# A Gram product per sample in column strips and row halves, in place of one 128-wide product per four samples

### Which function is being tuned?

```python
e = jnp.stack([tbl_0[ids[:, 0]], ..., tbl_31[ids[:, 31]]], axis=1)   # 2048 x 32 x 64
gram = jnp.einsum('bnd,bmd->bnm', e, e)
rows, cols = jnp.triu_indices(32, k=1)
z = gram[:, rows, cols]                                              # 2048 x 496
h = jnp.concatenate([z, dense_ctx], axis=1)                          # 2048 x 512
h = jnp.maximum(h @ W_top1 + b_top1, 0.0)                            # 512 -> 512
h = jnp.maximum(h @ W_top2 + b_top2, 0.0)                            # 512 -> 256
y = h @ W_top3                                                       # 256 -> 1
```

### What was edited?

Each sample now has a Gram product of its own: `emb_t` of 64 dimensions by 32 fields is both the stationary and the moving operand. The product of sample i of four writes the 32 partitions from 32 i on, a column strip of the array; the halves of a super tile lie on partitions 0 to 63 and 64 to 127, two row halves of the array. Only wanted cells are computed. A super tile has two batches of 128 samples where it had eight of 32, placed in the first two of the eight slots between which the other work of a step is spread. A batch is evicted by one copy and one masked copy, each 128 partitions by 512 numbers as before. `folded` shrinks to a quarter, so the tables loaded at the start are staged in other buffers, and one conversion of ids on ScalarE gets a wait of its own.

```diff
+SLOTS = 8
+GRAM_BATCHES = 2
+GRAM_IN_SLOT = (0, 1)
+BATCH_Q = QUADS // GRAM_BATCHES
...
-        folded = sb("folded", [P, 2, QUAD, HALF, QUADS], fp32)
+        folded = sb("folded", [P, 2, HALF, QUADS], fp32)
...
-        gram_ps = ps("gram_ps", [P, 2, TILES, BATCH_Q // TILES, 2, QUAD * HALF], fp32)
+        gram_ps = ps("gram_ps", [P, GRAM_BATCHES, TILES, BATCH_Q // TILES, FIELDS], fp32)
...
             def gram_batch(s, k):
                 pe.wait_ge(second_copied, GRAM_EMPTY + GRAM_BATCHES * s + k - 1)
-                for u in range(BATCH_Q):
-                    quad = BATCH_Q * k + u
-                    t, q = u % TILES, (BATCH_Q * k + u) // TILES
-                    e = emb_t[DIM * t:DIM * (t + 1), QUAD * q:QUAD * (q + 1), :]
-                    last = nc.tensor.matmul(gram_ps[:, k % 2, t, u // TILES].rearrange("p h ij -> p (h ij)"),
-                                            e.rearrange("p b f -> p (b f)"),
-                                            e.rearrange("p b (h j) -> p h b j", h=2),
-                                            start=True, stop=True)
+                pe.sem_inc(grams_begun, 1)
+                for u in range(BATCH_Q // TILES):
+                    for i in range(QUAD):
+                        for t in range(TILES):
+                            e = emb_t[DIM * t:DIM * (t + 1), QUAD * (BATCH_Q // TILES * k + u) + i, :]
+                            last = nc.tensor.matmul(gram_ps[FIELDS * i:FIELDS * (i + 1), k, t, u, :], e, e,
+                                                    start=True, stop=True)
                 last.then_inc(gram_ready, 1)
...
-                for k in range(GRAM_BATCHES):
+                for k in range(SLOTS):
...
-                    gram_batch(s, k)
+                    if k in GRAM_IN_SLOT:
+                        gram_batch(s, GRAM_IN_SLOT.index(k))
...
+                else:
+                    act.wait_ge(onehot_ready, UNITS * (s - 1) - (UNITS - FIRST_UNITS) + PIECES[piece][1])
...
+            def copy_first(s, k, parity):
+                act.wait_ge(gram_ready, GRAM_BATCHES * s + k + 1)
+                nc.scalar.copy(folded[:, parity, :, BATCH_Q * k:BATCH_Q * (k + 1)].rearrange("p j (q t) -> p j q t", t=TILES),
+                               gram_ps[:, k, :, :, 0:HALF].rearrange("p t q j -> p j q t")).then_inc(first_copied, 1)
...
+            def fold_second(s, k, parity):
+
+                dve.wait_ge(first_copied, GRAM_BATCHES * s + k + 1)
+                dve.sem_inc(folds_begun, 1)
+                nc.vector.copy_predicated(
+                    folded[:, parity, :, BATCH_Q * k:BATCH_Q * (k + 1)].rearrange("p j (q t) -> p j q t", t=TILES),
+                    second_sb[:].unsqueeze(2).unsqueeze(2).to_broadcast([P, HALF, BATCH_Q // TILES, TILES]),
+                    gram_ps[:, k, :, :, HALF:FIELDS].rearrange("p t q j -> p j q t")).then_inc(second_copied, 1)
```

More of the change, by code:

```diff
@@ L17 @@
 WARM_FIRST, WARM_NEXT, WARM_LAST = 40, 10, 32
-BATCH_Q = 8
-GRAM_BATCHES = QUADS // BATCH_Q
+SLOTS = 8
+GRAM_BATCHES = 2
+GRAM_IN_SLOT = (0, 1)
+BATCH_Q = QUADS // GRAM_BATCHES
 GROUP_F = 4
@@ L49 @@
 assert [u for units in TURN_UNITS + GRAM_UNITS for u in units] == list(range(UNITS))
-GRAM_UNITS += [[]] * (GRAM_BATCHES - len(GRAM_UNITS))
+GRAM_UNITS += [[]] * (SLOTS - len(GRAM_UNITS))
 READY_MADE = 3
-assert READY_MADE < RING and READY_MADE <= PIECES[0][1] and not any(GRAM_UNITS[GRAM_BATCHES - READY_MADE + 1:])
-CONVERT_BEFORE = range(GRAM_BATCHES - len(PIECES), GRAM_BATCHES)
+assert READY_MADE < RING and READY_MADE <= PIECES[0][1] and not any(GRAM_UNITS[SLOTS - READY_MADE + 1:])
+CONVERT_BEFORE = range(SLOTS - len(PIECES), SLOTS)
 assert not any(GRAM_UNITS[CONVERT_BEFORE[0] + 2:])
@@ L86, in slot_meaning @@
     assert sorted(rows.ravel()) == list(range(HIDDEN1))
-    return rows, np.tile(second, (QUAD, QUAD))
+    return rows, np.tile(second, (QUAD, 1))
 def build(nc, ids, tables, dense, w1, b1, w2, b2, w3, identity, second, looked_ids, first_rows, out):
@@ L119, in build @@
         ident_sb = sb("ident_sb", [P, P], fp32)
-        second_sb = sb("second_sb", [P, QUAD * HALF], i32)
+        second_sb = sb("second_sb", [P, HALF], i32)
         split_sb = sb("split_sb", [TP, SPAN_AT[-1], PARTS, DIM], bf16)
@@ L125, in build @@
         onehot = sb("onehot", [TP, RING, SPAN_MAX, SUPER], bf16)
[L127 to L131, removed]
+        spare = [(8, emb_t[0:TP].rearrange("p b f -> p (b f)")), (1, h2[0:TP].rearrange("p o b -> p (o b)")),
+                 (3, folded[0:TP].rearrange("p h j q -> p (h j q)")),
+                 (3, rows[0:TP, 1, 0:UNITS].rearrange("p u t d -> p (u t d)")),
+                 (1, pairs[0:TP, 1].rearrange("p i j q -> p (i j q)"))]
+        whole = []
+        for many, flat in spare:
+            first = len(whole)
+            for u in range(first, min(first + many, UNITS)):
+                whole.append(flat[:, (SPAN_AT[u] - SPAN_AT[first]) * DIM:(SPAN_AT[u + 1] - SPAN_AT[first]) * DIM])
         residue = [h1[0:TP].rearrange("p o b -> p (o b)"), pairs[0:TP, 0].rearrange("p i j q -> p (i j q)")]
         turn_ps = ps("turn_ps", [P, 2, GROUP_F, P], fp32)
-        gram_ps = ps("gram_ps", [P, 2, TILES, BATCH_Q // TILES, 2, QUAD * HALF], fp32)
+        gram_ps = ps("gram_ps", [P, GRAM_BATCHES, TILES, BATCH_Q // TILES, FIELDS], fp32)
         mlp_ps = ps("mlp_ps", [P, 2, 2, SUPER], fp32)
@@ L174, in build @@
         folds_begun = sem("folds_begun")
+        grams_begun = sem("grams_begun")
         block = ctx.enter_context(nc.Block())
@@ L181, in move_cells @@
             return engine.dma_start(pairs[FIELDS * jq:FIELDS * (jq + 1), parity, i],
-                                    folded[FIELDS * i:FIELDS * (i + 1), parity, i, CHUNKS * jq:CHUNKS * (jq + 1), :])
+                                    folded[FIELDS * i:FIELDS * (i + 1), parity, CHUNKS * jq:CHUNKS * (jq + 1), :])
         @block.sync
@@ L342, in stay_warm @@
                 for _ in range(products):
-                    nc.tensor.transpose(gram_ps[:, 0, 0].rearrange("p u h ij -> p (u h ij)")[:, 0:P], ident_sb[:], ident_sb[:])
+                    nc.tensor.transpose(gram_ps[:, 0, 0].rearrange("p q n -> p (q n)")[:, 0:P], ident_sb[:], ident_sb[:])
             def step(s, parity, turn, mlp=True, ahead=True):
@@ L441, in step @@
                         convert(s + 2, CONVERT_BEFORE.index(k))
-                    act.wait_ge(gram_ready, GRAM_BATCHES * s + k + 1)
-                    nc.scalar.copy(folded[:, parity, :, :, BATCH_Q * k:BATCH_Q * (k + 1)].rearrange("p i j (q t) -> p (i j) q t", t=TILES),
-                                   gram_ps[:, k % 2, :, :, 0, :].rearrange("p t q ij -> p ij q t")).then_inc(first_copied, 1)
+                    if k in GRAM_IN_SLOT:
+                        copy_first(s, GRAM_IN_SLOT.index(k), parity)
             def high(u):
@@ L517, in step @@
                         follow(s + 1, TURN_UNITS[g], 1 - parity)
-                for k in range(GRAM_BATCHES):
+                for k in range(SLOTS):
                     if ahead:
                         follow(s + 1, GRAM_UNITS[k], 1 - parity)
-                        if k >= GRAM_BATCHES - READY_MADE:
-                            make_onehot(s + 2, k - (GRAM_BATCHES - READY_MADE))
+                        if k >= SLOTS - READY_MADE:
+                            make_onehot(s + 2, k - (SLOTS - READY_MADE))
                     if mlp and k == LAYER3_BEFORE:
                         layer3_drain(s - 1)
[L525 to L530, removed]
+                    if k in GRAM_IN_SLOT:
+                        fold_second(s, GRAM_IN_SLOT.index(k), parity)
             def take_high(u):
```

### What did one profiled run look like?

One profiled execution on the slowest core, in us unless ns is written; L12 is line 12 of the kernel. 1 busy time (PEld: TensorE's weight loads), 2 busy tenths in 40 slices (PEclk: granted clock), 3 DMA queues, 4 the chain that ended last, 5 costly groups with the idle time before them and its releaser, 6 DMA issues.

```text
span 441.4 us, 10272 instructions
## 1 busy us (share of the span) xinstructions
PE 388.2 (88%) x3800; PEld 349.6 (79%) x3800; DVE 269.7 (61%) x1194; ACT 141.8 (32%) x237; POOL 310.6 (70%) x302
## 2 busy tenths in 40 slices
PE   5019965997999999997999999998999999996987
PEld 5018855997999889985998799878998899876865
DVE  0229993995996379633993499256963796352300
ACT  0434432323521352144312531162213521451312
POOL 5779887777778777777787777777777778771200
PEclk9659998999899999998999999998999999999999
DMA  5443732144224312532244123513261125311100
GB/s 92 146 147 134 212 142 93 29 105 117 48 57 134 82 43 60 126 91 42 64 114 101 28 69 72 154 30 67 58 156 44 43 59 130 83 40 47 35 16 2
DMA packets 22771, 36.53 MB, mean 83 GB/s; under 512 B 10421, under 2 KB 14453, under 8 KB 21599
## 3 DMA queue, kind: packets, MB, share of 16 engines
q1 hardware_dynamic: 13192, 26.12, 16.6%
q0 software_dynamic: 9536, 9.78, 15.5%
HBM read 31.67 MB, written 0.01 MB: 72 GB/s over the span
## 4 chain that ended last, share of the span: by engine, by line
POOL 69%; issue 21%; PE 4%; DMA 2%; SPq 2%; DVE 1%; ACT 1%; POOLq 0%; DVEq 0%
POOL rows L248 69%; PE mlp_ps L319 2%; PE gram_ps L307 1%; SPq L181 1%; PE mlp_ps L329 1%; DVE folded L527 1%; DMA rows<-tbl,index 1%; ACT folded L443 1%; SPq L210 0%; DMA index<-ids 0%; DMA pairs<-folded 0%; DMA pairs<-dense 0%; PE gram_ps L343 0%; PE mlp_ps L336 0%; PE turn_ps L280 0%
## 5 line engine op out<-in xcount | busy, mean ns | idle before, releaser
L248 POOL DMA_INDIRECT rows<-tbl,index x292 | 307.4, 1053 | 91.9 <-issue 88.7
L294 PE MATMUL turn_ps<-split_sb,onehot 125*128 125x192 bf16 x1912 | 178.3, 251 | 30.8 <-DVE split_sb L541 25.9
L294 PEld LDWEIGHTS turn_ps<-split_sb,onehot 125*128 125x128 bf16 x1912 | 162.7, 100 | 37.0 <-DVE split_sb L541 27.5
L493 DVE TENSOR_SCALAR onehot<-place 125x256 bf16<-125x256 f16 x980 | 154.8, 244 | 3.2 <-ACT place L422 3.2
L527 DVE COPY_PREDICATED folded<-second_sb,gram_ps 128x512 f32<-128x512 int32 x64 | 46.5, 726 | 87.1 <-ACT folded L443 86.9
L307 PE MATMUL gram_ps<-emb_t 64*128 64x128 f32 x1024 | 75.1, 288 | 4.0 <-DVE folded L527 3.6
L307 PEld LDWEIGHTS gram_ps<-emb_t 64*128 64x128 f32 x1024 | 63.4, 191 | 18.7 <-issue 12.1
L500 DVE TENSOR_REDUCE rows<-turn_ps 128x128 f32<-128x384 f32 x110 | 60.4, 550 | 21.4 <-PE turn_ps L294 20.7
L443 ACT COPY folded<-gram_ps 128x512 f32<-128x512 f32 x64 | 37.4, 584 | 107.1 <-PE gram_ps L307 107.1
L319 PE MATMUL mlp_ps<-pairs,w_sb 128*128 128x256 f32 x256 | 59.0, 385 | 1.0 <-DMA pairs<-dense 1.0
L395 ACT COPY emb_t<-mlp_ps 128x512 f32<-128x512 f32 x58 | 34.1, 587 | 66.0 <-PE mlp_ps L280 60.2
(11 more groups left out here) (23 smaller groups left out, 65.3 us busy)
## 6 DMA issues: line engine op xcount, KB each, us to landing
ids<-looked_ids SPq DMA_DIRECT2D x8, 1750.0 KB
rows<-tbl,index POOLq DMA_INDIRECT x292, 2.5
pairs<-folded SPq DMA_DIRECT2D x122, 32.0 KB
folded<-tbl SPq DMA_DIRECT2D x5, 312.5 KB
emb_t<-tbl SPq DMA_DIRECT2D x5, 250.0 KB
ids<-looked_ids SPq DMA_DIRECT2D x3, 375.0 KB
w_sb<-w SPq DMA_DIRECT2D x1, 1024.0 KB, 6.7
folded<-tbl SPq DMA_DIRECT2D x4, 250.0 KB
```

Of the source, the lines that this page charges most:

```text
L248: nc.gpsimd.indirect_dma_start(rows[:, parity, slot, t, :], None, tables[f][:, :], bass.IndirectOffsetOnAxis(index[:, parity, t, f:f + 1], 0),
L294: last = nc.tensor.matmul(turn_ps[:, u % 2].rearrange("p k b -> p (k b)")[:, t * PARTS * DIM:(t + 1) * PARTS * DIM], onehot[:, u % RING, c ...
L493: last = nc.vector.tensor_scalar(onehot[:, u % RING, c, :], place[:, u, :], float(c), None, ALU.is_equal)
```

### How fast was the old version?

| what | before |
|---|---|
| time, median of 3 | 441.43 us |
| time of the profiled execution | 443.25 us |
| span in its profile | 441.4 us |
| TensorE busy, matmuls | 388.2 us (88%) |
| GpSimd busy | 310.6 us (70%) |
| VectorE busy | 269.7 us (61%) |
| ScalarE busy | 141.8 us (32%) |
| mean granted TensorE clock | 0.957 |
| chain of waits, share of GpSimd's gathers | 69% |
| chain of waits, share of issue | 21% |

### What did the forecast say?

GpSimd's gathers and TensorE were taken to fill the loop almost evenly. To 441.4 us came about 10 us for seven super tiles and 2 for the tail: 453 us, 8 times in 10 between 434 and 482.

### Did it help?

New time over old: 1.0904, so slower.

| what | after | before |
|---|---|---|
| time, median of 10 runs each, taken together | 484.83 us (478.24 to 490.61) | 442.51 us (439.14 to 450.01) |
| time of the profiled execution | 484.04 us | 443.25 us |
| span in its profile | 482.2 us | 441.4 us |
| TensorE busy, matmuls | 389.0 us (81%) | 388.2 us (88%) |
| TensorE idle (span less busy) | 93.2 us | 53.2 us |

The kernel became slower: the ratio is 1.0904, 95% interval 1.0846 to 1.0962. Executions of one kernel fall into a faster and a slower state, and every ratio here compares the faster ones alone, so that it differs a little from the ratio of the medians. The evictions did get cheaper (VectorE's masked copies are 16 in place of 64 and take 11.6 us instead of 46.5, ScalarE's take 9.4 instead of 37.4), but the time did not hang on them: TensorE sets it now.

The account below looks back on a forecast made before the run.

Parts of the forecast that it names:

- 1.4 us of slack in each super tile: In the loop: TensorE idles 5.5 us per 200 us awaiting gathered rows, so about 1.4 us per super tile is free.
- The Gram's price: Gram on TensorE: 24 ns per instruction, 12.3 us per super tile instead of 9.4, 1.5 beyond the slack.
- the overlap that the prediction worried about: Gram products on TensorE: strips of one half might overlap only in part, hence an estimated 24 ns per instruction.
- The tail: After the last gather: the last super tile's Gram, copy and fold take 14.2 us instead of 12.0, 2 more.
- The prediction's way to a faster kernel: Gram: eight array tiles overlap fully, 5.1 us per super tile, gathers set the loop, tail 7 us: 436 us; faster 0.38.

### Why was the prediction wrong?

The direction was right and was held likelier than the other (0.52), but 453 us was forecast, with 482 us as the upper bound, and 484.83 us was measured. Two steps failed: the prediction gave TensorE 1.4 us of slack in each super tile, which the loop didn't have, and it priced the new products only by themselves, with nothing for what they do to the granted clock of the work behind them.

**The main cause.** The new Gram starves TensorE of instructions. Its 4,096 matmul records, two for each product, each with its weight load, run faster than blocks of 256 instructions are brought, so that in a dense batch the engine waits mostly 1.2 to 2.5 us at each further block: 40.5 us of idle time before Gram products, where there had been 4.0. After these gaps the granted clock is often at the lower of its two levels (1.2 and 2.4 GHz), which costs the untouched look-ups 20.1 us (178.3 to 198.4). Against this stands a gain of 22.4 us in the Gram's own busy time (75.1 to 52.7). With the same products spread in eight pieces among look-ups and layers, and nothing taken away, the idle time was 9.4 us, the look-ups took 180.7 us, and the kernel 439.05 us, 0.8% faster than before the change. That the small products as such don't lower the clock was shown there, and again by filling the gaps with thrown-away work: the mean granted clock went from 0.890 to 0.957 and the look-ups to 178.9 us, with the Gram's products and their order as they were. How much idle time it takes stays open: with the products reordered so that one column strip follows the other, 32.4 us of gaps were left and the look-ups took 182.6 us.

**The Gram's price was nearly right, by luck.** The prediction took 24 ns per record, because the strips might overlap only in part, and came to 12.3 us per super tile. Measured were (52.7 + 40.5) / 8 = 11.7 us. But the array was not slow: in a run without a gap at the upper clock (granted 1.00) 128 records took 1.35 us, less one latency of 0.2 some 9 ns each. The rest was waiting, and waiting had a second price, in the clock of the work behind it. With the four strips worked one after the other the products were busy 21.3 us longer; their gaps gave back 8.1 us and the look-ups 15.8, and the kernel was no slower (478.11 us). So the overlap that the prediction worried about was not what cost the time.

**The slack was not there.** The prediction read 5.5 us of idle TensorE before the transposes, in 200 us of the loop, as waiting for gathered rows, and so let 1.4 us of new work in each super tile cost nothing. The profile had called that idle time "issue" and not a wait for the gathers, and it came in two pieces, one for each turn of the loop, 2.87 us in this one:

```profile
202.15 1.16 PE L307 MATMUL gram_ps<-emb_t 64*128 64x128 f32 x16
206.19 1.11 PE L280 MATMUL mlp_ps<-ident_sb,rows 128*128 128x128 f32 x4 [2.87 <-issue]
```

It stands where the loop jumps back, and the transposes behind it turn fields that were looked up and wait for no gather in the code. It stays after the change (6.7 us in all, 3.3 and 3.4, with one packet of the instruction queue in each of the two gaps) and in the spread kernel (7.3), whose turn is shorter than before. The Trainium skill ("Runtime: NRT & Kernel Launch", Instruction fetch mechanics) says that a taken branch to a page that isn't at hand stalls on its fetch; that the gap recurs once per turn agrees, but no run here took the jump out. The only wait for gathered rows in the loop and the last step was 2.4 us, at the very end. So 2.4 us in the whole kernel were slack, where the prediction counted on seven times 1.4. In the loop TensorE was as full as GpSimd: of a turn of 93.76 us it was busy 90.89, and the other 2.87 are this gap. What was added to it lengthened a turn: 106.67 us instead of 93.76.

**The clock was no term of the sum.** It is worth 20.1 us in the look-ups alone, and the first layer-1 block after the last Gram took 9.8 us where the next one took 7.1. That covers more than half of what the forecast missed (484.8 - 453 = 32 us). The slack that wasn't there, 9.8 less 2.4, makes another 7.4; 3.4 are the longer wait of layer 3 for ScalarE, since no Gram batch stands between layers 2 and 3 any longer, and 2.7 the longer waits of the look-ups. Against these the Gram itself cost some 5 us less than forecast.

**The tail.** Behind the last gather the Gram of the last super tile was forecast to grow by 2 us, to 14.2 with one copy and one masked copy. Its products took 11.8 us from 440.99 to 452.76, and the eviction behind it was not in the chain, because the network of the super tile before still had to run. From the start of the last Gram to the end of the last copy of the output it took 39.4 us instead of 36.6; the slower layer 1 alone accounts for 2.7.

**The prediction's way to a faster kernel** (records 10 ns apart, 5.1 us per super tile, 436 us) had the array right: the spread kernel's Gram was busy 55.0 us, 6.9 per super tile, and its time was 439.05 us. What it lacked was the condition that instructions come as fast.

### What carries over to other kernels?

When work is cut into more and smaller instructions, count the instructions per microsecond of the densest stretch and not only array time: runs of the same length between idle gaps labelled "issue", with one instruction packet for each gap, point to the stream as the limit. Then put the small instructions between long ones instead of making them cheaper; here the kernel took 45.8 us less with the same products in eight pieces. And before idle time of an engine is counted as slack, look at what ended it: "issue" once per turn of a loop is no wait for data.

### What did the runs show of the hardware that was not expected?

- TensorE's instructions came in packets of 16 KB, 256 instructions. A dense stretch of small products got one packet per 3.5 to 3.7 us (products resumed at 444.89, 448.62 and 452.08 us), which is 27 to 29 ns per matmul with its weight load, while the array did them in 9 ns. With the slower order, strip after strip, the pace was nearly the same: products resumed after 3.5 and 3.9 us.
- Two row halves with four strips in turn finished 128 records in 1.35 us; strip after strip the same number took 2.05 us, both at a granted clock of 1.00. Neighbours in different strips did overlap.
- Behind Gram batches with idle gaps of 1.9 and 2.1 us the granted clock was 0.64 and 0.57, in the mean, over look-ups of 6 to 8 us; behind another, of 2.2 us, it stayed at 1.00. With thrown-away products put into the gaps the kernel had 0.957 over its span, as before the change.
- GpSimd's gathers took 975 ns in the mean instead of 1053, with VectorE less busy (241.5 us instead of 269.7, in a longer span). That the one caused the other was not tested.
